# Segment softmax with one scan each way and its sums inside the second pass, and turned one-hots compared from spread rows

## What was changed

Softmax. The forward scan of maxima is done bank by bank as the banks are turned, from no carry. The backward total of each line is taken from it by a reduction over the line's first segment (`in_first`, flags that an added scan in the first pass makes). Both carries are then found together, the forward one is put in by an elementwise operation, and the backward scan is done once, bank by bank, each followed by the subtraction, ScalarE's exponential and TensorE's turn of that bank. The scan of sums is moved into the first body of the second pass, its carry and the turns of the maxima and sums into the first two bodies.

One-hots of the first pass. The destinations are stored once to DRAM as rows; a DMA spreads a group's row of 512 over all partitions (1 KB each, f16), four groups ahead, and VectorE compares it with the lane number in one operation, which gives the turned one-hot. TensorE's turn and ScalarE's copy of it go. Two additions of biases (3200 numbers on each partition) move from GpSimd after the first pass to VectorE, in ten pieces of 640 in the first body of the first pass.

```diff
+        dst_spread = [onehot[:, j, 0:U * P // 2].bitcast(F16) for j in range(RING)]
...
+            by_group = dst_rows.rearrange("(g u) e -> g (u e)", u=U)
+            def spread_rows_of(g, slot):
+                sp.dma_start(dst_spread[slot], by_group[bass.DynSlice(g, 1), :].rearrange("a e -> (a e)").partition_broadcast(P)).then_inc(sem(f"ring_in{slot}"), 16)
+            sp.wait_ge(sem("selected"), ROUNDS)
+            for g in range(RING - 1):
+                spread_rows_of(g, g)
...
+                if not (last and j + RING - 1 >= UNROLL):
+                    if not (first and j == 0):
+                        hold(sp, sem("a_onehotT"), k * UNROLL + j, "sp")
+                    spread_rows_of(k * UNROLL + j + RING - 1, (j + RING - 1) % RING)
...
-            pool.wait_ge(sem("params_ready"), 6)
-            pool.tensor_tensor(h[:, :, :], h[:, :, :], rows[:, 0:1, :].to_broadcast([P, NW, D]), ALU.add).then_inc(sem("biases_in"), 1)
-            pool.tensor_tensor(x[:, :, :], x[:, :, :], rows[:, 5:6, :].to_broadcast([P, NW, D]), ALU.add).then_inc(sem("biases_in"), 1)
...
-            make_onehot(onehot[:, 0, :], 0, sem("a_onehot"))
+            def turned_onehot(g, slot, k, first):
+                hold(v, sem(f"ring_in{slot}"), (k * (UNROLL // RING) + first) * 16, "v")
+                v.tensor_scalar(onehotT[:, g, :], dst_spread[slot], lane[:, 0:1], None, ALU.is_equal).then_inc(sem("a_onehotT"), 1)
+            turned_onehot(0, 0, 0, 1)
+            def add_biases(j):
+                of, row = (h, 0) if j < RING else (x, 5)
+                ws = slice(j % RING * (NW // RING), (j % RING + 1) * (NW // RING))
+                step(v.tensor_tensor(of[:, ws, :], of[:, ws, :], rows[:, row:row + 1, :].to_broadcast([P, NW // RING, D]), ALU.add))
...
-                if not (first and j < RING - 1):
-                    hold(v, sem("a_turned"), g + 2 - RING, "v")
-                make_onehot(onehot[:, (j + 1) % RING, :], g + 1, sem("a_onehot"))
+                if not (last and j == UNROLL - 1):
+                    if not (first and j == 0):
+                        v.wait_ge(sem("a_k"), g)
+                    turned_onehot((j + 1) % 2, (j + 1) % RING, k, (j + 1) // RING + 1)
...
+                if first:
+                    add_biases(j)
                 if first and j == LB + 2:
                     node_rows()
                     line_joints()
+                    step(v.tensor_tensor_scan(in_first[:, :], keep[:, 0:LINE], node_of_ps[:, 0:1].to_broadcast([P, LINE]), 1.0, ALU.mult, ALU.bypass))
...
-            scores = ps[:, 0:LINE]
-            def scan_lines(out_, flags, data, initial, op0, op1, done):
-                v.tensor_tensor_scan(out_, flags, data, initial, op0, op1).then_inc(done, 1)
-            def carry_over(nth, row_scan, row_shift):
-                v.wait_ge(sem("row_mm"), nth + 1)
+            step(v.tensor_scalar(pen_first, in_first[:, :], -NONE, NONE, ALU.mult, ALU.add))
+            def in_bank(b):
+                return slice(b * BANK, (b + 1) * BANK)
+            for b in range(LB):
+                c = in_bank(b)
+                v.wait_ge(sem("lines_turned"), LB + b + 1)
+                if b:
+                    v.wait_ge(sem("l_scan"), b)
+                v.tensor_tensor_scan(line_a[:, c], pen[:, c], ps[:, c], line_a[:, b * BANK - 1:b * BANK] if b else NONE, ALU.add, ALU.max).then_inc(sem("l_scan"), 1)
+            settle()
+            v.wait_ge(sem("l_scan"), LB)
+            v.tensor_tensor_reduce(line_b, line_a, pen_first, 1.0, NONE, ALU.add, ALU.max, first_total).then_inc(sem("l_scan"), 1)
+            v.wait_ge(sem("row_mm"), 1)
+            for row, at in ((row_in, B7), (row_in_back, B7 + P)):
+                v.tensor_copy(as_heads(row[:, 0:P]), by_head(ps[0:1, at:at + P])).then_inc(sem("row_v"), 1)
+            v.wait_ge(sem("row_v"), 2)
+            v.tensor_tensor_scan(row_out[:, 1:P + 1], through_pen[:, 0:P], row_in[:, 0:P], NONE, ALU.add, ALU.max).then_inc(sem("row_v"), 1)
+            v.tensor_tensor_scan(row_back[:, 0:P][:, ::-1], back_pen[:, 0:P][:, ::-1], row_in_back[:, 0:P][:, ::-1], NONE, ALU.add, ALU.max).then_inc(sem("row_v"), 1)
+            v.wait_ge(sem("row_v"), 4)
+            v.tensor_tensor(by_head(row_carry), as_heads(row_out[:, 0:P]), as_heads(joined_pen[:, 0:P]), ALU.add).then_inc(sem("row_v"), 1)
+            v.tensor_tensor(by_head(row_carry_back), as_heads(row_back[:, 1:P + 1]), as_heads(joined_pen[:, 1:P + 1]), ALU.add).then_inc(sem("row_v"), 1)
+            v.wait_ge(sem("carry_mm"), 1)
+            v.tensor_copy(carry[:, :], ps[:, B7 + 2 * P:B7 + 2 * P + 2]).then_inc(sem("carry_out"), 1)
+            v.wait_ge(sem("carry_out"), 1)
+            v.wait_ge(sem("l_scan"), LB + 1)
+            v.scalar_tensor_tensor(line_a, pen_first, carry[:, 0:1], line_a, ALU.add, ALU.max).then_inc(sem("l_scan"), 1)
+            v.wait_ge(sem("l_scan"), LB + 2)
+            for n_, b in enumerate(reversed(range(LB))):
+                c = in_bank(b)
+                v.tensor_tensor_scan(line_b[:, c][:, ::-1], pen[:, b * BANK + 1:(b + 1) * BANK + 1][:, ::-1], line_a[:, c][:, ::-1],
+                                     line_b[:, (b + 1) * BANK:(b + 1) * BANK + 1] if n_ else carry[:, 1:2], ALU.add, ALU.max).then_inc(sem("l_scan"), 1)
+                v.wait_ge(sem("l_scan"), LB + 3 + n_)
+                v.tensor_tensor(line_a[:, c], ps[:, c], line_b[:, c], ALU.subtract).then_inc(sem("l_less"), 1)
+            step(v.memset(row_out[:, 0:1], 0.0))
+            def sum_lines(b):
+                c = in_bank(b)
+                if b:
+                    v.wait_ge(sem("l_scan"), LINE_SCANS + b)
+                v.tensor_tensor_scan(line_a[:, c], keep[:, c], line_a[:, c], line_a[:, b * BANK - 1:b * BANK] if b else 0.0, ALU.mult, ALU.add).then_inc(sem("l_scan"), 1)
+            def sums_by_row():
+                settle()
+                v.wait_ge(sem("row_mm"), 2)
                 v.tensor_copy(as_heads(row_in[:, 0:P]), by_head(ps[0:1, B7:B7 + P])).then_inc(sem("row_v"), 1)
-                v.wait_ge(sem("row_v"), 3 * nth + 1)
-                row_scan().then_inc(sem("row_v"), 1)
-                v.wait_ge(sem("row_v"), 3 * nth + 2)
-                row_shift(by_head(row_carry)).then_inc(sem("row_v"), 1)
-                v.wait_ge(sem("carry_mm"), nth + 1)
-                v.tensor_copy(carry[:, :], ps[:, B7 + P:B7 + P + 1]).then_inc(sem("carry_out"), 1)
-                v.wait_ge(sem("carry_out"), nth + 1)
-            back_pens = pen[:, 1:LINE + 1][:, ::-1]
-            v.wait_ge(sem("lines_turned"), LB + LB)
-            scan_lines(line_a, pen[:, 0:LINE], scores, NONE, ALU.add, ALU.max, sem("l_scan"))
-            carry_over(0, lambda: v.tensor_tensor_scan(row_out[:, 1:P + 1], through_pen[:, 0:P], row_in[:, 0:P], NONE, ALU.add, ALU.max),
-                       lambda o: v.tensor_tensor(o, as_heads(row_out[:, 0:P]), as_heads(joined_pen[:, 0:P]), ALU.add))
-            scan_lines(line_a, pen[:, 0:LINE], scores, carry[:, 0:1], ALU.add, ALU.max, sem("l_scan"))
-            v.wait_ge(sem("l_scan"), 2)
-            scan_lines(line_b[:, ::-1], back_pens, line_a[:, ::-1], NONE, ALU.add, ALU.max, sem("l_scan"))
-            carry_over(1, lambda: v.tensor_tensor_scan(row_back[:, 0:P][:, ::-1], back_pen[:, 0:P][:, ::-1], row_in[:, 0:P][:, ::-1], NONE, ALU.add, ALU.max),
-                       lambda o: v.tensor_tensor(o, as_heads(row_back[:, 1:P + 1]), as_heads(joined_pen[:, 1:P + 1]), ALU.add))
-            scan_lines(line_b[:, ::-1], back_pens, line_a[:, ::-1], carry[:, 0:1], ALU.add, ALU.max, sem("l_scan"))
-            v.wait_ge(sem("l_scan"), 4)
-            for b in range(LB):
-                c = slice(b * BANK, (b + 1) * BANK)
-                v.tensor_tensor(line_a[:, c], ps[:, c], line_b[:, c], ALU.subtract).then_inc(sem("l_less"), 1)
-            step(v.memset(row_out[:, 0:1], 0.0))
-            v.wait_ge(sem("l_exp"), LB)
-            scan_lines(score[:, :], keep[:, 0:LINE], line_a, 0.0, ALU.mult, ALU.add, sem("l_scan"))
-            settle()
-            carry_over(2, lambda: v.tensor_tensor_scan(row_out[:, 1:P + 1], through[:, 0:P], row_in[:, 0:P], 0.0, ALU.mult, ALU.add),
-                       lambda o: v.tensor_tensor(o, as_heads(row_out[:, 0:P]), as_heads(joined[:, 0:P]), ALU.mult))
-            v.wait_ge(sem("lines_turned"), 2 * LB + LB)
-            scan_lines(line_b, keep[:, 0:LINE], line_a, carry[:, 0:1], ALU.mult, ALU.add, sem("l_scan"))
+                v.wait_ge(sem("row_v"), 7)
+                v.tensor_tensor_scan(row_out[:, 1:P + 1], through[:, 0:P], row_in[:, 0:P], 0.0, ALU.mult, ALU.add).then_inc(sem("row_v"), 1)
+                v.wait_ge(sem("row_v"), 8)
+                v.tensor_tensor(by_head(row_carry), as_heads(row_out[:, 0:P]), as_heads(joined[:, 0:P]), ALU.mult).then_inc(sem("row_v"), 1)
+            def carry_sums():
+                v.wait_ge(sem("carry_mm"), 2)
```

(128 more changed lines are left out.)

79 lines of the change are left out of this document (40 added, 39 removed).

## What the kernel has to compute

```python
q = (x @ Wq).reshape(n, H, D)
k = (x @ Wk).reshape(n, H, D)
v = (x @ Wv).reshape(n, H, D)
scores = jnp.einsum('ehd,ehd->eh', q[row], k[col]) / math.sqrt(D)
smax = jax.ops.segment_max(scores, col, num_segments=n)
exp = jnp.exp(scores - smax[col])
ssum = jax.ops.segment_sum(exp, col, num_segments=n)
alpha = exp / (ssum[col] + 1e-08)
out = jax.ops.segment_sum(v[row] * alpha[..., None], col, num_segments=n)
attn = out.reshape(n, C) @ Wo + bo
```

## Where the time went without the edit

| | before |
|---|---|
| time, median of 3 (lowest to highest) | 2100.21 us (2099.79 to 2100.69) |
| the profiled execution: time, span | 2100.49 us, 2098.9 us |
| PE busy | 1646.9 us, 78% |
| DVE busy | 1445.9 us, 69% |
| ACT busy | 532.7 us, 25% |
| POOL busy | 882.8 us, 42% |
| granted TensorE clock, mean | 0.892 |
| DMA | 259.14 MB, mean 123 GB/s |

### One profiled run, no edit

The page is one execution under the profiler, slowest core; times in us unless marked ns, Lnnn a source line. Parts: engine busy times, 40 slices in busy tenths (PEclk is TensorE's granted clock), DMA queues, the critical chain, the costliest instruction groups (busy, mean ns, idle before and its releaser), DMA issues.

```text
span 2098.9 us, 40566 instructions
## 1 busy us (share of the span) xinstructions
PE 1646.9 (78%) x11849; PEld 1479.2 (70%) x11850; DVE 1445.9 (69%) x2965; ACT 532.7 (25%) x1085; POOL 882.8 (42%) x890
## 2 busy tenths in 40 slices
PE   4554799996577788877844868859988988899886
PEld 2333688885466777777734867559988888888885
DVE  5755688857566655566579887487767777667774
ACT  1234333334211111111102676530011111111112
POOL 1000000001777777777722640100007777777773
PEclk9855799998789999999976998879999999999998
DMA  3112455532555555555521775004434444434442
GB/s 86 63 52 79 161 166 171 170 113 71 150 152 166 163 163 162 157 165 165 161 64 41 228 206 154 1 1 126 142 110 122 120 118 120 115 111 120 116 116 70
DMA packets 291216, 259.14 MB, mean 123 GB/s; under 512 B 34039, under 2 KB 270358, under 8 KB 290854
## 3 DMA queue, kind: packets, MB, share of 16 engines
q1 hardware_dynamic: 256742, 173.57, 27.3%
q0 software_dynamic: 34368, 84.21, 14.7%
HBM read 187.46 MB, written 70.19 MB: 123 GB/s over the span
## 4 chain that ended last, share of the span: by engine, by line
PE 54%; DVE 15%; issue 13%; POOL 12%; ACT 3%; DMA 2%; DVEq 0%; POOLq 0%; SPq 0%; ACTq 0%
POOL gath L671 11%; PE ps L2016 11%; PE ps L1925 6%; PE ps L1947 6%; PE ps L2127 5%; PE ps L1868 5%; PE ps L2031 4%; PE ps L1749 4%; PE ps L2138 3%; DVE onehot L1071 2%; DVE onehot L800 1%; DVE scratch L1291 1%; DMA gath<-h_rows,idx_stage 1%; PE ps L2153 1%; PE ps L2106 1%
## 5 line engine op out<-in xcount | busy, mean ns | idle before, releaser
L671 POOL DMA_INDIRECT gath<-qv_rows,idx_stage x420 | 405.4, 965 | 635.9 <-DMA qv_rows<-qkv 508.3
L671 POOL DMA_INDIRECT gath<-h_rows,idx_stage x385 | 377.2, 980 | 341.2 <-DMA h_rows<-h 224.2
L2138 PE MATMUL ps<-h,scratch 128*128 128x128 f32 x2750 | 328.4, 281 | 4.3 <-DVE scratch L1490 3.8
L2138 PEld LDWEIGHTS ps<-h,scratch 128*128 128x128 f32 x2750 | 324.2, 198 | 5.4 <-DVE scratch L1490 4.8
L800 DVE TENSOR_SCALAR onehot<-iota_node,dloc 128x128 f32<-128x128 f32 x1124 | 261.9, 311 | 16.6 <-PE ps L1868 14.9
L2016 PE MATMUL ps<-qkv,scratch 128*128 128x256 f32 x1000 | 255.4, 411 | 0.0
L1490 DVE TENSOR_TENSOR scratch<-score,ps 128x3200 f32<-128x3200 f32 x55 | 191.7, 3487 | 91.5 <-PE ps L2153 88.1
L2016 PEld LDWEIGHTS ps<-qkv,scratch 128*128 128x128 f32 x1000 | 204.4, 212 | 29.0
L1253 DVE TENSOR_TENSOR hT<-ps,gath 128x512 f32<-128x512 f32 x110 | 75.8, 689 | 190.1 <-PE ps L2031 174.0
L1613 ACT ACTIVATE qkv<-ps 128x800 uint16 x152 | 127.2, 837 | 267.1 <-PE ps L1947 267.1
L1636 ACT ACTIVATE hT<-ps 128x512 f32<-128x512 f32 x111 | 66.3, 597 | 416.5 <-PE ps L1749 416.5
(11 more groups left out here) (312 smaller groups left out, 2263.9 us busy)
## 6 DMA issues: line engine op xcount, KB each, us to landing
gath<-sums_rows SPq DMA_DIRECT2D x200, 200.0 KB, 2.8
sums_rows<-qkv SPq DMA_DIRECT2D x152, 200.0 KB, 1.9
v_park<-gath SPq DMA_DIRECT2D x110, 256.0 KB, 3.3
gath<-v_park SPq DMA_DIRECT2D x110, 256.0 KB, 3.3
gath<-in_edge_attr SPq DMA_DIRECT2D x440, 64.0 KB
gath<-qv_rows,idx_stage POOLq DMA_INDIRECT x420
gath<-h_rows,idx_stage POOLq DMA_INDIRECT x385
score<-edge_src SPq DMA_DIRECT2D x55, 64.0 KB, 2.9
```

The costliest lines, as they stand in the source:

```text
L671: pool.indirect_dma_start(gath[:, i, 0:width], None, table[:, :], bass.IndirectOffsetOnAxis(ap=idx_stage[:, j // RING, i:i + 1], axis=0)). ...
L2138: i = pe.matmul(ps[:, B7:B7 + D], sel_home[home][:, b * P:(b + 1) * P], h[:, b, :], start=b == 0, stop=b == NW - 1)
```

## On the chip

Run time stayed within half a per cent, down by 0.41%.

| | before | after |
|---|---|---|
| time, median (lowest to highest), 5 runs each on one chip | 2100.69 us (2099.79 to 2108.51) | 2092.89 us (2090.97 to 2094.45) |
| ratio, with its 95% interval | | 0.9959 [0.9944, 0.9974] |
| profiled execution, span | 2098.9 us | 2091.0 us |
| PE, DVE, ACT, POOL busy | 78, 69, 25, 42% | 77, 67, 22, 41% |
| scores of the first pass complete | 1079.0 us | 1061.0 us |

The kernel is 0.41% faster, 8.6 us by the ratio, which is 7.8 us between the medians; 23 us were forecast, and the time lies above the stated range. The last three lines of the table say where the gain went: the kernel after is 40.8 us ahead where the second pass starts and 3.4 us ahead where it ends. The second pass, counted from its first weighing to its last, has grown from 142.1 to 179.5 us.

What follows compares the result with a forecast made beforehand. GpSimd's gathers were taken to pace the first pass, other engines having slack. First pass 12 + softmax 23 - second pass 11 - row preparation 1 = 23 us saved, giving 2077 us, range 2066 to 2089.

Steps and rivals of the forecast that it cites:

- Steady first pass: First pass, 517 to 1050 us: GpSimd's gathers (0.95 us, 0.30 before) set the pace; removing TensorE's turn and ScalarE's copy gives nothing.
- the earlier preparation of rows: Preparing the rows earlier was forecast to cost 1 us.
- The stall in the first body: First pass, first body: flag scan and bias pieces delay a product by about 7.5 us; the gathers stall once, 5.5 us.
- The end of the first pass: After the gathers: moving GpSimd's bias additions saves about 13.5 us; missing turns and a clock that does not fall, 4 more.
- The softmax stage: Between first and second pass: 67.4 us before, the new chain counted at 44.5 us, 23 us less.
- The second pass: Takes back sum scan (8 us), carry (5 us), seven TensorE turns; first body grows by about 6, second by 5.
- The strongest way to a slower kernel: Gathers slowed 4% each, 21 us; VectorE's added work holds up the second pass 30 us: 2107 us; slower 0.04.

## Afterwards

### Why the prediction was wrong

**The main cause of the measured outcome.** Up to the start of the second pass the change gains 40.8 us in the traces, and the second pass takes 37.4 of them back. The largest part of that is an order on ScalarE: in the written-out second body it makes each odd one-hot behind the copy of the bank that TensorE has just turned, so that TensorE waits for the one-hot and ScalarE for the turn. With the one-hots made two groups earlier, and nothing else changed, the kernel took 2081.24 us, 0.9913 of before where the change as given has 0.9959, and its second pass was 14.5 us shorter in the trace. With one matmul of the sums' carry moved ahead of that body as well, it took 2077.61 us, 0.9893 of before. By the ratios these two orders are worth 13.9 us, of 14.4 that were missing from the forecast gain.

**Steady first pass: right, but for some 3 us.** The step was that gathers on GpSimd set the pace, 1.25 us each, so that missing turns on TensorE and the added DMA of 128 KB a group are of no matter. The DMA share rose from 0.58 to 0.72 between 600 and 1049 us and the granted clock fell from 0.93 to 0.86, and nearly all gathers went on at 0.94 to 0.95 us with 0.30 before them. The last gather starts 7.0 us later than before. Of this 1.0 us is there from the first gather on, as forecast for the earlier preparation of rows, 2.9 us are the stall of the next paragraph, and some 3 us are gathers that took a little longer. The kernel with only the bias additions moved lost 2.9 us between its first and its last gather too, so these 3 us cannot be laid to the added DMA.

**The stall in the first body: right, over-sized.** The added flag scan, 7.6 us, was to delay a product by 7.5 us and with it the gather that needs the product's buffer, which had 1.8 us to spare; the stall was put at 5.5 us. The product came 7.5 us later and the gather waited 3.2 us, 2.9 more than usual. The forecast took the gather before the one that needs the buffer (that one stood at 597.53 us before, with 2.1 us to spare), and GpSimd now came to it 2.5 us later by itself.

**The end of the first pass: right in its main term, a second one too small.** The step was 13.5 us for GpSimd's bias additions holding up VectorE's comparisons and 4 us for the missing turns. Moving only the additions took 12.2 us off the kernel, and the four comparisons fell from 14.35 to 0.87 us. The Trainium skill (SBUF — State Buffer, section SBUF: two separate sides) says that GpSimd and some operations of VectorE contend for a shared pair of ports, which is an exclusive lock held for a whole instruction while the other engine waits. The trace agrees so far that one comparison, 0.28 us in the median, is recorded with 13.76 us and ends with the second addition; its record starts 0.36 us before that of the first addition, so the trace does not show that the earlier one took the ports. From the last gather to the complete scores it was 30.3 us before, 15.8 with the additions moved and 5.3 with the whole change: 25.0 us less, where 17.5 were forecast. By subtraction the rest of the change, which is the turned one-hots above all, is worth about 10 us there and not 4. As the timelines read, TensorE's whole backlog of turns and picked rows is gone, and not only the turns of the last groups; no run changed the one-hots alone. They gave nothing in the steady part, and this at its end. Less the 7.0 us by which the last gather is later, the scores were complete 18 us earlier, where 11 were forecast.

**The softmax stage: right.** 23 us less were forecast between the complete scores and the second pass. It went from 68.2 to 45.4 us.

**The second pass: the step that failed.** It was put at 11 us, as a sum of added busy time: 6 for the scan of sums in the first body and 5 for the carry and seven turns in the second. Measured are 37.4 us. Up to the node factors (computed behind the eighth of the eleven bodies), by the traces of kernels that change one thing after another, 37.5 us are made up of
- 15.6 us, ScalarE's order (135.9 us with it, 120.3 without), 2.6 of them by a pause of TensorE at the denominators' store that the other order misses;
- 3.4 us, the carry's matmul placed behind TensorE's pause and the first group of the second body, so that VectorE waited 5.6 us for it (120.3 to 116.9);
- 9.9 us, the carry, the line operation and seven turns with what they still hold up (116.9 to 107.0 with them left out);
- 8.6 us, all that is left against the kernel before (107.0 to 98.4): on TensorE the first body is 4.4 us longer (22.6 against 18.2), its pause ahead of the second body 5.0 us longer than at the same point before (5.5 against 0.5), and what follows 0.8 us shorter.

So the first body grew by 4.4 us where 6 were forecast, and the second body's added work cost 9.9 us, not 5, up to the factors. In time even that does not show: with this work left out the kernel took 2078.28 us, no less than the 2077.61 us with it and both orders mended, since VectorE then waited 8.5 us at the factors for GpSimd's gathers. The forecast put the waits between the engines at nothing: it added up busy time for each engine alone, and did not follow through the order in which one engine's program serves two others (15.6 and 3.4 us) nor foresee the pause (5.0 us). With both orders mended the kernel was 22.5 us faster than before by the ratio, which is about the forecast 23 us. Since the measured gain ahead of the second pass was larger than forecast, that is no proof of the sum.

**The strongest way to a slower kernel** had its second half right in kind: it had VectorE's added work hold up the second pass by 30 us, and the pass grew by 37.4, though more by ScalarE's order than by VectorE's work. It was taken as the unlikely case, and it happened. Its first half, gathers slower by 4% or 21 us, did not. Its 2107 us do not follow from its two halves: 21 us more on the gathers and 30 in place of 11 on the second pass, on top of 2077, make 2117.

**Written-out code: ruled out where it could be tried.** With the second body of the kernel before written out, the time was 0.9994 of before, with 1 inside the interval. The Trainium skill (Runtime: NRT & Kernel Launch, section Instruction fetch mechanics) says that a taken branch whose target lies outside the current two-page window of instructions stalls the fetch, and names this as one reason why kernels prefer to be written out; this run, which writes out one body of ten groups, shows neither a gain nor a loss of 0.2%.

**Still open.** The pause of 5 us is argued, not shown. In eight places of seven traces TensorE comes to a load of column numbers 1.9 to 4.3 us after the issue of a store of 1792 KB, and each time it stands for 3.4 to 5.5 us; in four places it comes there about 1 us after the issue, and does not (last section). No kernel was run in which the store was moved alone.

### What to carry to other kernels

When work is moved into a pipelined loop, follow each engine's program in order and ask which of its steps now waits for another engine's newest step; whatever stands behind it has lost its lead. Make the pipelined step first, the inserted one after it. Where an insertion is in lockstep, doing the same work by itself can be cheaper: 0.9935 against 0.9959 of before, with intervals that overlap, and 9.4 us less in the trace. And read a chain to its next limit before pricing a removal: with the sums' work left out, 8.5 us went straight into a wait for GpSimd's gathers.

### What the runs showed of the hardware

A pause tied to a store was not expected. TensorE loads its column numbers into registers once in five groups, which usually shows as 0.5 to 1.6 us of "issue" between groups. In the kernel after, the store of maxima is issued at 1129.51 us, TensorE ends a group at 1131.44 and goes on at 1136.94:

```profile
1129.51 0.60 POOL L779 DMA_DIRECT2D max_rows<-hT  x1 [72.82 <-issue]
...
1136.94 2.07 PE L1948 MATMUL ps<-gath,onehot 128*128 128x128 f32 x8 [5.50 <-issue]
```

That is 7.43 us after the issue of the store. With the sums' work left out it is 7.43 us as well (1129.71 to 1137.14), with the one-hots ahead 7.44 (1128.70 to 1136.14), with the carry ahead 7.44 (1130.08 to 1137.52). In the kernel before, the store of denominators does it at another group, 3.4 us of idle that end 7.67 us after its issue:

```profile
1180.16 0.58 POOL L735 DMA_DIRECT2D den_rows<-hT  x1
...
1187.83 11.14 PE L1868 MATMUL ps<-gath,onehot 128*128 128x128 f32 x80 [3.40 <-issue]
```

The kernel after has a second such pause, at its own store of denominators:

```profile
1175.24 0.59 POOL L779 DMA_DIRECT2D den_rows<-hT  x1
...
1182.95 12.13 PE L1948 MATMUL ps<-gath,onehot 128*128 128x128 f32 x80 [4.18 <-issue]
```

So have the kernel with only the bias additions moved (4.32 us of idle, ending 6.68 us after the issue) and the kernel before with a body written out (4.79 and 7.64 us). With the one-hots ahead there is none at this store:

```profile
1173.12 4.62 PE L1953 MATMUL ps<-gath,onehot 128*128 128x128 f32 x40 [1.30 <-issue]
...
1176.62 0.59 POOL L779 DMA_DIRECT2D den_rows<-hT  x1
...
1179.29 4.73 PE L1953 MATMUL ps<-gath,onehot 128*128 128x128 f32 x40 [1.55 <-issue]
```

TensorE ends its group 1.1 us after the issue there. In the other three kernels without a pause at this store it ends it 0.9 to 1.1 us after, and in the eight places with one 1.9 to 4.3 us after. In the kernel with the sums' work done by itself TensorE goes on 6.5 us after the issue of the store of maxima, with a turn, which needs no such load.

While the store of maxima is under way the DMA share is 0.94 (window of the kernel after), and behind the pause the granted clock is 0.57, so that a group of eight records takes 2.07 us and not 1.06:

```profile
1132.00:1137.00 5.00, 0.06 (x1) 0.07 (x1) 1.99 (x7) 0.78 (x2) 0.00 (x0) 0.75 0.94 291
1137.00:1142.00 5.00, 5.00 (x24) 4.76 (x25) 2.40 (x2) 0.00 (x0) 3.83 (x3) 0.57 0.57 148
```

A pause of 5 us so costs somewhat more than itself. That it is the load of registers that waits fits the places where it happens; these traces do not show what it waits for.

The backward scan cut into slices costs 1.27 to 1.28 us for 512 numbers with a carried start, 8.9 us for seven against 7.6 for the whole, and lets the subtraction, the exponential and the turn of each bank follow at once.
